# A norm between two layers moved from VectorE to GpSimd, in three parts set wider apart, in an eight-core hybrid of window attention, token MLPs, causal attention and experts

## The diff under test

The norm of passes 2 and 3 goes to GpSimd, which already has it for pass 1 (`squares`, with sums over channels as halving adds). Its three parts, of 8, 8 and 9 tiles, start at slots 50, 58 and 66 instead of 50, 55 and 60; the roots follow at +5 instead of +3, and the values at +6 instead of +3, so at 56, 64 and 72 instead of 53, 58 and 63. The seven transposes move from slots 59, 61, 64, 66, 69, 71, 72 to 61, 62, 68, 70, 76, 77, 78, and the first maxima of the next pass from no earlier than slot 64 to 66. `out`, `final` and the masks keep their slots.

```diff
--- before.py
+++ after.py
@@ -409,7 +409,7 @@
             return 1
         return ffn_base(p - NB) + FFN["out1"] + 2 - (p - 1) * PER
 
-    VALUES_TO_MAX = 14
+    VALUES_TO_MAX = 16
 
 
     MAX_TIMES = []
@@ -462,7 +462,7 @@
                 at = (p - 1) * PER + (4, 12, 20, 28, 38, 48, 58)[f]
                 at = min((x[0] for x in BATCHES), key=lambda t: abs(t - at))
             else:
-                at = (p - 1) * PER + values_at(p) + (9, 11, 14, 16, 19, 21, 22)[f]
+                at = (p - 1) * PER + values_at(p) + (11, 12, 18, 20, 26, 27, 28)[f]
             timed += [(at, ("vT", p, f)), (at + (4 if p < NB else 3), ("q", p, f))]
         if p:
             at = (p - 1) * PER + values_at(p)
@@ -470,8 +470,8 @@
                 for part, x in enumerate((0, 6)):
                     timed += [(at - 29, ("res", p, part)), (at - 11, ("rs", p, part)), (at - 9 + x, ("vr", p, part))]
             else:
-                for part, res in enumerate((0, 5, 10)):
-                    timed += [(at + res, ("res", p, part)), (at + res + 3, ("rs", p, part)), (at + res + 3, ("vr", p, part))]
+                for part, res in enumerate((0, 8, 16)):
+                    timed += [(at + res, ("res", p, part)), (at + res + 5, ("rs", p, part)), (at + res + 6, ("vr", p, part))]
         last = (p + 1) * PER
         timed += [(last - 14, ("out", p, 0, DONE)), (last + 4, ("ors", p, 0, DONE)), (last + 4, ("xn", p, 0, DONE))]
         timed += [(last + 8, ("out", p, DONE, NT)), (last + 11, ("ors", p, DONE, NT)), (last + 12, ("xn", p, DONE, NT))]
@@ -495,8 +495,7 @@
     FILL_BANK = next(b for b in range(RING) if b not in {PLACE[x] % RING for x in BANKED if x[:2] == ("ffn", LAST_PASS)})
     MASK = {n: i for i, n in enumerate(n for n in range(NS) if diagonal(n))}
 
-    BY_DVE = {x for x in WORK if x[0] in ("out", "xn") and x[2] or x[0] == "res" and x[1] >= NB or
-              x[:2] == ("out", LAST_PASS)}
+    BY_DVE = {x for x in WORK if x[0] in ("out", "xn") and x[2] or x[:2] == ("out", LAST_PASS)}
     POOL_STAT = {x: n for n, x in enumerate(y for y in WORK if y[0] in ("res", "out") and y not in BY_DVE)}
     DVE_STAT = {x: n for n, x in enumerate(y for y in WORK if y[0] in ("res", "out") and y in BY_DVE)}
     VALUE_PARTS = {x: n for n, x in enumerate(y for y in WORK if y[0] == "vr")}
@@ -650,6 +649,10 @@
                         continue
                     if kind == "res":
                         a, b = part_tiles(x)
+                        if x[1] >= NB:
+                            pool.wait_ge(out_added, 2 * (x[1] - NB) + (1 if b <= HALF_TILES else 2))
+                            if not x[2]:
+                                pool.wait_ge(log_ready, ROOT[("rs", x[1] - 1, len(VALUES[x[1] - 1]) - 1)] + 1)
                         squares(x, a, b, MEAN[:, a:b], RES[:, a:b])
                     elif kind == "out":
                         p = x[1]
@@ -1117,20 +1120,6 @@
                         if p:
                             dve.wait_ge(log_ready, ROOT[("ors", p - 1, a, b)] + 1)
                         nc.vector.tensor_reduce(VAR[:, 1, a:b], sq, AX.X, ALU.add).then_inc(dve_var, 1)
-                    elif x in BY_DVE and kind == "res":
-                        p = x[1]
-                        a, b = part_tiles(x)
-                        mean, res, sq, t = MEAN[:, a:b], RES[:, a:b], SQR[:, a:b], m.T[:, image(p), a:b]
-                        dve.wait_ge(out_added, 2 * (p - NB) + (1 if b <= HALF_TILES else 2))
-                        if not x[2]:
-
-                            dve.wait_ge(vr_ready, VALUE_PARTS[("vr", p - 1, len(VALUES[p - 1]) - 1)] + 1)
-                            dve.wait_ge(log_ready, ROOT[("rs", p - 1, len(VALUES[p - 1]) - 1)] + 1)
-                        step(nc.vector.tensor_reduce(mean, t, AX.X, ALU.add))
-                        step(nc.vector.scalar_tensor_tensor(out=res, in0=mean[:, :, None].to_broadcast([P, b - a, C]),
-                                                            scalar=-1.0 / C, in1=t, op0=ALU.mult, op1=ALU.add))
-                        step(nc.vector.tensor_tensor(sq, res, res, ALU.mult))
-                        nc.vector.tensor_reduce(VAR[:, 0, a:b], sq, AX.X, ALU.add).then_inc(dve_var, 1)
                     elif x in BY_DVE and kind == "xn":
                         _, p, a, b = x
                         xn = XN[:, image(p), a:b]
```

## The computation

```python
def _ln_t(v, eps=1e-05):
    m = jnp.mean(v, axis=-1, keepdims=True)
    s = jnp.var(v, axis=-1, keepdims=True)
    return (v - m) / jnp.sqrt(s + eps)
...
t = t + _L2_attn_ref(_ln_t(t), L2_attn_W_Q, L2_attn_W_K, L2_attn_W_V)
t = t + _L2_ffn_ref(_ln_t(t), L2_ffn_gate_w, L2_ffn_gate_b, L2_ffn_weight1, L2_ffn_weight2)
t = t + _L3_attn_ref(_ln_t(t), L3_attn_Wq, L3_attn_Wk, L3_attn_Wv)
t = t + _L3_ffn_ref(_ln_t(t), L3_ffn_gate_w, L3_ffn_gate_b, L3_ffn_weight1, L3_ffn_weight2)
```

## Baseline

| what | before |
|---|---|
| median of three runs | 721.83 us |
| the profiled execution's own time | 724.29 us |
| its span, slowest core (all cores) | 722.6 us (717.2 to 722.6) |
| busy in the span: TensorE, VectorE, ScalarE, GpSimd | 574.9, 511.8, 371.7, 174.1 us |
| chain that ended last: TensorE, VectorE, GpSimd | 36%, 15%, 1% |
| the norm on VectorE, lines 1129, 1130, 1132, 1133, six parts in all | 2.5, 3.0, 4.0, 2.6 us |
| ends of the first part's sums on VectorE and of its values on GpSimd, for pass 3 | 577.39 and 581.21 us |
| GpSimd's add of block 3 (slot 50), start and length, ahead of pass 3 | 575.73 us, 0.47 us |

### Its profile

How to read it: one execution, slowest core, us unless ns; L and a number is a source line. 1 busy time by engine, 2 the same in 40 slices (tenths; PEclk the granted TensorE clock), 3 DMA queues, 4 the chain that set the end, 5 groups by cost and what they waited for, 6 DMA issues and landing times.

```text
span 722.6 us, 15222 instructions; the slowest of 8 cores (717.2 to 722.6 us)
## 1 busy us (share of the span) xinstructions
PE 574.9 (80%) x5852; PEld 417.6 (58%) x5852; DVE 511.8 (71%) x1264; ACT 371.7 (51%) x757; POOL 174.1 (24%) x301
## 2 busy tenths in 40 slices
PE   0506788878875687379998999978989889999976
PEld 0204456656553443266776866767857668667834
DVE  4695857777955687969875788747887667886431
ACT  3212557776633333125767465647555565656821
POOL 6390009000000101565110420033410144210110
PEclk9998689999975857558999999989999999999996
DMA  6000000000000000000000000000000000000101
GB/s 125 1 0 1 1 2 3 3 2 3 2 3 0 1 0 1 0 1 2 2 2 1 3 2 1 1 2 2 2 1 2 1 1 3 2 1 3 24 1 23
DMA packets 28639, 4.19 MB, mean 6 GB/s; under 512 B 28120, under 2 KB 28280, under 8 KB 28568
## 3 DMA queue, kind: packets, MB, share of 16 engines
q1 hardware_dynamic: 28568, 3.22, 3.5%
HBM read 2.26 MB, written 0.80 MB: 4 GB/s over the span
## 4 chain that ended last, share of the span: by engine, by line
PE 36%; DVE 15%; issue 2%; ACT 2%; POOL 1%; DVEq 0%; ACTq 0%
PE attn_r L919 12%; DVE attn_mx L1149 10%; PE attn_r L824 9%; PE attn_r L841 7%; PE attn_r L890 1%; DVE attn_qT L1184 1%; PE attn_r L808 1%; PE attn_r L871 1%; PE attn_sm L795 1%; PE attn_r L832 1%; PE attn_r L751 1%; PE attn_sm L789 1%; ACT attn_e L982 0%; PE attn_r L879 0%; ACT attn_hi L1010 0%
## 5 line engine op out<-in xcount | busy, mean ns | idle before, releaser
L1149 DVE TENSOR_REDUCE attn_mx<-attn_r 128x1 f32<-128x512 f32 (+4 forms) x336 | 190.8, 626 | 28.6 <-PE attn_r L841 27.1
L982 ACT ACTIVATE attn_e<-attn_r 128x512 f32<-128x512 f32 (+2 forms) x336 | 169.4, 577 | 60.6 <-PE attn_r L824 59.6
L824 PE MATMUL attn_r<-attn_qT,attn_vT 128*128 128x512 f32 (+4 forms) x436 | 124.4, 385 | 8.4 <-DVE attn_mx L1149 3.7
L841 PE MATMUL attn_r<-attn_vT,attn_qT 128*128 128x512 f32 (+3 forms) x436 | 121.9, 380 | 4.3 <-DVE attn_qT L1184 2.3
L841 PEld LDWEIGHTS attn_r<-attn_vT,attn_qT 128*128 128x128 f32 x436 | 75.6, 200 | 26.9 <-DVE attn_mx L1149 10.1
L919 PE MATMUL attn_r<-attn_e,attn_v 128*32 128x128 f32 (+1 forms) x2600 | 89.0, 279 | 0.2
L824 PEld LDWEIGHTS attn_r<-attn_qT,attn_vT 128*128 128x128 f32 x436 | 71.7, 196 | 28.4 <-DVE attn_mx L1149 9.9
L919 PEld LDWEIGHTS attn_r<-attn_e,attn_v 128*32 128x32 f32 x2600 | 78.0, 114 | 14.8 <-DVE attn_mx L1149 7.5
L1780 PE MATMUL win_mx<-win_mk,win_xw 113*64 113x196 f32 x256 | 29.0, 374 | 37.3 <-DVE win_mk L1979 21.6
L688 POOL TENSOR_SCALAR_AFFINE_SELECT attn_e<-attn_e 128x128 f32<-128x128 f32 (+2 forms) x76 | 24.6, 329 | 117.7 <-ACT attn_e L982 115.6
L1780 PEld LDWEIGHTS win_mx<-win_mk,win_xw 113*64 113x64 f32 x256 | 21.6, 155 | 44.6 <-issue 42.9
(11 more groups left out here) (343 smaller groups left out, 1004.4 us busy)
## 6 DMA issues: line engine op xcount, KB each, us to landing
attn_qT<-attn_nm SPq DMA_DIRECT2D x96, 0.5 KB, 2.1
T<-in_x SPq DMA_DIRECT2D x2, 384.0 KB, 4.5
L2f_wide<-in_L_wide SPq DMA_DIRECT2D x1, 544.5 KB, 4.9
L3f_wide<-in_L_wide SPq DMA_DIRECT2D x1, 544.5 KB, 5.5
win_mq<-win_nmt SPq DMA_DIRECT2D x32, 3.1 KB, 1.7
out<-T SPq DMA_DIRECT2D x2, 256.0 KB, 3.7
out<-T SPq DMA_DIRECT2D x2, 128.0 KB, 3.7
mlp_weights<-in_mlps SPq DMA_DIRECT2D x1, 213.0 KB, 3.4
```

The costliest lines, as they stand in the source:

```text
L824: last = nc.tensor.matmul(bank_of(x)[:, o:o + c1 - c0], VT[:, p % 2, u * P:(u + 1) * P], QT_[:, p % 2, j * QB + c0:j * QB + c1], start=Tru ...
L841: return nc.tensor.matmul(bank_of(x)[:, o:o + c1 - c0], QT_[:, p % 2, q0:q0 + P], VT[:, p % 2, c0:c1], start=start, stop=stop)
L982: nc.scalar.activation(E[0:r, n % RE, 0:w], bank_of(x)[0:r, 0:w], ACT.Exp).then_inc(exp_done, 1)
L1149: return nc.vector.tensor_reduce(to, frm, AX.X, ALU.max)
```

## Timing with the edit

The edit cost 5.6% of the run time.

The changed kernel takes 762.18 us (median of four runs, 762.11 to 762.97) against 721.96 us for the kernel before on the same chip: the ratio is 1.0557, with an interval of 1.0537 to 1.0577. It is slower by 40 us, where 12 were forecast. Some executions of a kernel fall into a slower state, in which one die shows a lower granted clock; all times and ratios here are of the others, and each ratio is to the kernel before on the same chip.

The account below looks back on a forecast made before the run. TensorE was taken as the limit. Per pass, +8 for the third part, +1.5 for the first, -1 for VectorE and -2.5 for slack gave +6; twice that is +12: 734 us, between 723 and 744.

Parts of the forecast that it names:

- the late wait: Before passes 2 and 3, TensorE waits about 8 us for the third part's values, queued behind GpSimd's 20-tile sums.
- slack absorbed later: Term of -2.5 us per pass, taken off the sum of the added waits.
- The first part: First values ready near 585 instead of 581.2 us, transpose two slots later; TensorE's wait grows, counted +1.5 us per pass.
- The relief of VectorE: 12.1 us of norm leaves VectorE over two passes; because VectorE has gaps there, counted as -1 us per pass.
- The strongest way to the other side: First wait swallowed, VectorE's relief full (6 us a pass), late wait mostly in slack: about 716 us; chance of faster 0.12.
- the first wait: TensorE's wait for the first part's values, 2.4 us a pass, which the later transpose slot might swallow whole.

## Review

### Why the direction was right and the size was wrong

**The main cause, forecast rightly.** The kernel lost 40 us. In GpSimd's fixed order the third part's values came to stand behind the sums of 20 tiles, which wait for block 4 of the attention. The prediction read off that TensorE would wait about 8 us for them in each of the two passes; it waited 7.75 us in both. With only that part's root and values put ahead of the sums, and all else as changed, the kernel took 732.18 us instead of 762.18: 30 of the 40 us hang on this one place in an order. With the new slots and the norm still on VectorE the wait was as long, 7.75 and 7.74 us, so the engine of the norm did not cause it.

**The step that failed: what a wait costs.** The prediction charged 8 us for the late wait and took 2.5 off as slack absorbed later. Nothing was absorbed. The stretch with the wait, from GpSimd's add of block 4 to that of block 5, took 14.5 us more than the same stretch with the values in time (33.78 against 19.24 us): 7.75 us of waiting and 6.8 more. The 6.8 are the clock, a cost that the sum left out. The granted clock fell to 0.50 in the wait and stayed there for 12 us of full work; nine small scores took 2.07 us instead of 1.37. With 30 useless matmuls run in the wait, the stretch took 27.17 to 27.22 us in 15 of 16 cases (two passes on eight cores), 6.4 to 6.8 less, at a granted clock of 1.00; in the sixteenth the clock fell and it took 31.89. That kernel took 750.11 us. The trace of the kernel before shows such a fall too: ahead of pass 2 TensorE waited 1.40 and 2.34 us with little work between, and was granted 0.51 in the four microseconds from 480 us.

```profile
480.00:484.00 4.00, 2.82 (x20) 2.38 (x24) 1.37 (x3) 2.39 (x7) 1.87 (x3) 0.51 0.00 0
```

Twice 14.5 is 29 of the 40 us, where twice 5.5 was forecast. The transposes moved into the same stretch come with another 1.2 us a pass: it took 18.04 us in the kernel before.

**The first part, mis-sized and by another route.** The forecast was +1.5 us a pass, by TensorE waiting longer for the first values. The stretch from GpSimd's add of block 3 to that of block 4 grew by 0.8 and 3.6 us, but not by that wait, which vanished. ScalarE is the one held up: the root stands in its order ahead of exponentials, and GpSimd takes 5.3 us for the part (475.71 to 481.01) where VectorE took 1.83 (475.39 to 477.22). ScalarE idled 4.12 us, and TensorE, waiting for one of its exponentials, 4.53. VectorE's first and last instruction for the part, in the kernel before:

```profile
475.39 0.41 DVE L1129 TENSOR_REDUCE attn_mean<-T 128x8 f32<-128x256 f32 x1
476.80 0.42 DVE L1133 TENSOR_REDUCE attn_var<-mlp_sq 128x8 f32<-128x256 f32 x1
```

The growth is small only because two larger amounts nearly cancel: against the same slots with the norm on VectorE the stretch is 5.6 and 6.7 us longer (28.33 and 28.08 against 22.75 and 21.42), and those slots by themselves had made it 4.8 and 3.1 shorter. The prediction traced the data from norm to transpose and not what else stands behind the root on ScalarE.

**The relief of VectorE, outweighed.** The forecast was -1 us a pass for work taken off VectorE. VectorE did lose 10.1 us of work, but with the new slots the kernel with the norm on VectorE ran 12 to 14 us faster than with it on GpSimd, whichever way the third values stood. The work left an engine that had gaps there for one on the way to two others. The Trainium skill, "GPSIMD Engine Reference", section "Engine selection", puts two-input elementwise work at about twice as long on GpSimd and gives the sum along the free dimension to VectorE. Here the squares of 8 tiles took 0.61 us against 0.43 with VectorE undisturbed, so 1.4 times, and the centring 0.62 against 0.47; the sum over channels took one instruction of 0.41 us on VectorE and five on GpSimd, from 475.71 to 477.47.

**A gain of the change, not forecast as such.** The wider slots help: with the norm on VectorE and the third values in time they shortened the stretch between the adds of blocks 3 and 4 from 27.55 and 24.50 us to 22.75 and 21.42, against 1.2 us more in the next one, where the transposes had moved. That is 5.5 us in two passes, of which 1.5 went again in the blocks that followed; the kernel took 720.61 us, 0.3% under the kernel before.

**The rest.** The changed kernel also lost 3.2 us behind the last preparation (78.02 against 74.84 us). Of these 3.0 lie between two adds (664.09 to 681.82, 17.73 us, where the same took 14.73 before): the granted clock reads 0.66 and 0.50 from 672 to 680 us, and 1.00 throughout in the kernel before. Why it fell there is open; TensorE's one listed wait in the stretch, 1.2 us, is the same in both.

**The strongest way to the other side** was that the first wait goes, VectorE's relief counts in full and the late wait meets slack. The first wait did go, and ScalarE's wait took its place; the other two didn't happen.

### What to carry to other kernels

When work moves in a list that an engine walks in order, read what it now stands behind, and what that waits for; then do the same for every engine that relays the work, such as the one that takes a root between two others. Price a new wait of TensorE with the clock behind it: look for a wait of similar length in the trace at hand and compare the granted clock and the durations behind it. And when a change sets both an engine and a place, measure each alone: here the place cost 28 to 31 us and the engine 12 to 14, and one line gave the place's share back.

### What the runs showed of the hardware

- A wait of 7.75 us made its stretch 14.5 us longer. The clock was 1.00 before it, 0.68 and 0.50 within it, and 0.50 for another 12 us of full work before it rose.
- Thirty filler matmuls in such a wait, with 1.2 us left idle, took 6.4 to 6.8 us off the stretch in 15 of 16 cases. In the sixteenth the windows read 0.75 and 0.50 though the fillers and the gap were the same.
- In the kernel before, VectorE's squares of 8 tiles took 0.43 us at 476.33 and 1.12 us at 478.79, the second time while GpSimd worked on the values from 478.55 to 481.03. Ahead of pass 3 the two durations are the same. That GpSimd slows VectorE here is suggested by the overlap alone and was not tried.
